# Attention with a quantised linear tail: projection turns moved between halves, and the tail's loads moved behind a shift

**Profile.** The page is one execution under the profiler, slowest core; times in us unless marked ns, Lnnn a source line. Parts: engine busy times, 40 slices in busy tenths (PEclk is TensorE's granted clock), DMA queues, the critical chain, the costliest instruction groups (busy, mean ns, idle before and its releaser), DMA issues.

```text
span 725.9 us, 15859 instructions
## 1 busy us (share of the span) xinstructions
PE 655.5 (90%) x6205; PEld 179.4 (25%) x6205; DVE 647.9 (89%) x829; ACT 607.0 (84%) x1137; POOL 223.4 (31%) x370
## 2 busy tenths in 40 slices
PE   8888899999999999999898999999899998999931
PEld 2312222322222222323221232322222222222220
DVE  5689799899999899999997999999999999994287
ACT  5668798899998888899897988899899988899900
POOL 4941611220111416350340516350241113511413
PEclk9969999999999999999999999999999999999965
DMA  4164003342061012352061103342062000000401
GB/s 91 43 168 98 3 17 103 103 104 61 16 151 49 17 35 71 104 103 60 16 160 40 46 3 103 103 103 61 16 137 62 17 17 3 16 17 17 124 23 29
DMA packets 35734, 45.53 MB, mean 63 GB/s; under 512 B 7774, under 2 KB 17893, under 8 KB 35660
## 3 DMA queue, kind: packets, MB, share of 16 engines
q1 hardware_dynamic: 35084, 44.38, 23.4%
q10 hardware_dynamic: 576, 0.14, 0.1%
HBM read 21.77 MB, written 22.74 MB: 61 GB/s over the span
## 4 chain that ended last, share of the span: by engine, by line
DVE 57%; PE 36%; POOL 3%; issue 2%; DMA 2%; ACT 1%; SPq 0%; POOLq 0%; DVEq 0%; ACTq 0%
DVE neg_max L991 49%; PE psum L626 14%; PE psum L572 12%; PE psum L609 2%; PE psum L643 2%; DVE stats L1037 1%; PE psum L663 1%; DMA shift_scratch<-shift_turned 1%; PE psum L652 1%; PE psum L683 1%; DVE amax L1060 1%; PE psum L691 1%; POOL res L1491 1%; ACT probs L944 1%; DMA q_stack<-shift_scratch 1%
## 5 line engine op out<-in xcount | busy, mean ns | idle before, releaser
L991 DVE TENSOR_REDUCE neg_max<-psum 128x1 f32<-128x1024 f32 x488 | 564.4, 1211 | 29.4 <-PE psum L572 27.5
L944 ACT ACTIVATE probs<-psum 128x512 f32<-128x512 f32 x1024 | 547.0, 602 | 45.7 <-PE psum L609 37.7
L572 PE MATMUL psum<-k_stack,q_stack 51*128 51x512 bf16 x976 | 297.4, 385 | 35.3 <-DVE neg_max L991 22.1
L626 PE MATMUL psum<-probs,v_stage 128*32 128x256 f32 (+1 forms) x3808 | 321.1, 409 | 0.7 <-ACT probs L944 0.6
L609 PE MATMUL psum<-q_stack,k_stack 53*128 53x512 bf16 x1024 | 314.4, 385 | 0.1
L626 PEld LDWEIGHTS psum<-probs,v_stage 128*32 128x32 f32 x3808 | 75.1, 108 | 192.6 <-ACT probs L944 151.7
L572 PEld LDWEIGHTS psum<-k_stack,q_stack 51*128 51x128 bf16 x976 | 54.5, 94 | 258.2 <-DVE neg_max L991 211.7
L1346 POOL TENSOR_TENSOR shift_parts<-neg_max,zeros 128x16 bf16<-128x16 f32 x31 | 6.9, 222 | 335.3 <-DVE neg_max L991 335.1
L609 PEld LDWEIGHTS psum<-q_stack,k_stack 53*128 53x128 bf16 x1024 | 62.3, 94 | 21.4 <-ACT probs L944 16.6
L1374 POOL TENSOR_TENSOR v_stage<-v_full,bias_all 128x32 f32<-128x32 f32 x128 | 27.4, 255 | 0.0
L857 ACT ACTIVATE rest<-psum 128x1024 bf16<-128x1024 bf16 (+2 forms) x6 | 4.4, 739 | 26.0 <-PE psum L674 26.0
(11 more groups left out here) (123 smaller groups left out, 364.3 us busy)
## 6 DMA issues: line engine op xcount, KB each, us to landing
head_outputs<-heads_sb SPq DMA_DIRECT2D x32, 256.0 KB, 2.0
q_stack<-query_rows SPq DMA_DIRECT2D x30, 192.0 KB, 4.2
k_stack<-key_rows_scratch SPq DMA_DIRECT2D x30, 192.0 KB, 5.4
query_rows<-q_parts SPq DMA_DIRECT2D x18, 256.0 KB
key_rows_scratch<-k_parts SPq DMA_DIRECT2D x18, 256.0 KB
x_res<-in_x SPq DMA_DIRECT2D x4, 512.0 KB, 7.1
xT<-in_xt SPq DMA_DIRECT2D x3, 512.0 KB, 6.8
numer<-head_outputs SPq DMA_DIRECT2D x3, 512.0 KB, 5.0
```

Of the source, the lines that this page charges most:

```text
L572: mm = nc.tensor.matmul(max_slot(k)[:, kh, :], q_stack[rows, slot, head // 2, q0:q0 + 128], k_stack[rows, slot, head // 2, kh * 512:(kh + ...
L626: mm = nc.tensor.matmul(head_sum[32 * head:32 * head + VW, cols], v_stage[:, slot, kt, head, :], probs[:, HPS * (kt // 2) + head, kt % 2, ...
L944: nc.scalar.activation(probs[:, k, n, :], ring(b, h, "exp", 2 * k + n), ACT.Exp)\
L991: nc.vector.tensor_reduce(neg_max[:, h % 2, column:column + 1], max_slot(k), op=ALU.max, axis=AX.XY, negate=True).then_inc(max_taken, 1)
```

**Starting point.**

| what | before |
|---|---|
| median of 3 runs (lowest, highest) | 725.95 us (724.65, 728.66) |
| the profiled execution, its time and its span | 727.73 us, 725.9 us |
| VectorE busy | 647.9 us, 89% |
| TensorE busy (matmul) | 655.5 us, 90% |
| ScalarE busy | 607.0 us, 84% |
| chain that ended last, by engine | DVE 57%, PE 36% |
| line of the chain with the largest share | maximum reduction of VectorE, L991, 49% |
| one projection matmul, 128x512, L643 | 0.644 us median, 32 of them |
| idle of VectorE at the two turns of the second half, third batch | 0.94 and 0.73 us |
| idle of VectorE at the second turn of the fourth half, second and third batch | 0.73 and 0.73 us |
| idle of VectorE at the first turn of the fifth half, second and third batch | 0.60 and 0.60 us |
| idle of VectorE in the first units of the second half, third batch | 1.15, 0.75 and 0.52 us |
| 128x1024 maximum reductions, 16 in a row, fourth batch | 18.38 us |

**Computes.**

```python
# x: (4, 1024, 128), 16 heads of 8
q, k, v = proj(Wq, bq), proj(Wk, bk), proj(Wv, bv)
scores = einsum('bqhd,bkhd->bhqk', q, k) / sqrt(8) + alibi_bias
out = einsum('bhqk,bkhd->bqhd', softmax(scores), v).reshape(B, L, D)
x = layernorm(x + einsum('bld,ed->ble', out, Wo) + bo)
x_q, w_q = mxfp4_pseudo_quant(x, delta_act), mxfp4_pseudo_quant(weight, delta_w)
x = layernorm(x + einsum('bsd,od->bso', x_q, w_q) + bias)
```

**Modification.** The units of the own turns, so far 6 and 12 in every half, are set for each half: 1 and 4 in the fourth and eighth half, 1 and 12 in the fifth. The query projection of the next batch stays in the second half for the first batch only; for batches 3 and 4 it is done in the eighth half two batches ahead (in batches 1 and 2), and the load of x for it moves from the first half of the batch before to the sixth half of the one before that. In the first half the two loads of the tail (the sums and the numerators of the heads) are issued behind the transfers of the second half's shift instead of ahead of them, and the reciprocal of the sums moves from unit 15 of the first half to unit 4 of the second.

```diff
@@ -114,14 +114,18 @@
 
 
 EXPS = 2 * PAIRS
-OWN_AT = (6, 12)
-OWN_TURNS = len(OWN_AT)
+OWN_AT = ((6, 12), (6, 12), (6, 12), (1, 4), (1, 12), (6, 12), (6, 12), (1, 4))
+
+
+def own_at(b, h):
+
+    return OWN_AT[h]
 
 
 def own_work(b, h, n):
 
     first, last = b == 0, b == B - 1
-    return (False, not last, not first or n == 0, not last, not last, not first and n == 0, not first, False)[h]
+    return (False, first, not first or n == 0, not last, not last, not first and n == 0, not first, b + 2 < B)[h]
 
 
 def turns_in_order():
@@ -131,8 +135,8 @@
             for k in range(PAIRS):
                 yield b, h, "exp", 2 * k
                 yield b, h, "exp", 2 * k + 1
-                if k in OWN_AT and own_work(b, h, OWN_AT.index(k)):
-                    yield b, h, "own", OWN_AT.index(k)
+                if k in own_at(b, h) and own_work(b, h, own_at(b, h).index(k)):
+                    yield b, h, "own", own_at(b, h).index(k)
 
 
 TURNS = list(turns_in_order())
@@ -514,8 +518,10 @@
             def batch_row(b, first, last):
                 nb, tb = b + 1, b - 1
                 for h in range(HALVES):
-                    if h == 0 and not last:
+                    if h == 0 and first:
                         load_x(nb)
+                    if h == 5 and b + 2 < B:
+                        load_x(b + 2)
                     if h == 0 and not first:
                         load_stack(b, SLOTS - 1)
                         load_residual(tb, tb, ALL)
@@ -523,7 +529,6 @@
                         save_heads(b, h - 1)
                     elif not first:
                         save_heads(tb, HALVES - 1)
-                        load_heads(tb, tb, ALL)
                     if h == 1 and not first:
                         spread_inverse(tb, tb)
                     if h == 3 and not last:
@@ -543,6 +548,8 @@
                         load_early_heads()
                     if h < HALVES - 1:
                         place_shift(b, h + 1)
+                        if h == 0 and not first:
+                            load_heads(tb, tb, ALL)
                     elif not last:
                         place_shift(nb, 0)
                     if h == HALVES - 1 and not first:
@@ -593,6 +600,8 @@
                     pe.wait_ge(wf_turned, 1)
                 elif h == 2:
                     pe.wait_ge(o_copied, 2 * tb + n + 1)
+                elif h == 7:
+                    pe.wait_ge(q_copied, 2 * (b + 2) + n + 1)
                 elif h == 3:
                     pe.wait_ge(k_copied, 2 * nb + n + 1)
                 elif h == 4:
@@ -787,13 +796,15 @@
                             weigh_values(b, h, 0, None)
                         if k > 5:
                             weigh_values(b, h, (k - 4) // 2, k % 2)
-                        if k in OWN_AT:
-                            n = OWN_AT.index(k)
+                        if k in own_at(b, h):
+                            n = own_at(b, h).index(k)
                             if own_work(b, h, n):
                                 dst, half = ring(b, h, "own", n), (n * KT // 2, (n + 1) * KT // 2)
                                 wait_bank((b, h, "own", n))
                                 if h == 1:
                                     project(nb, dst, n, 0, q_ready)
+                                if h == 7:
+                                    project(b + 2, dst, n, 0, q_ready)
                                 if h == 2 and first:
                                     turn_weights(dst)
                                 if h == 2 and not first:
@@ -948,12 +959,14 @@
                             copy_heads(b, h - 1)
                         if k == 3 and h == 0 and not first:
                             copy_heads(tb, HALVES - 1)
-                        if k in OWN_AT:
-                            n = OWN_AT.index(k)
+                        if k in own_at(b, h):
+                            n = own_at(b, h).index(k)
                             if own_work(b, h, n):
                                 src = ring(b, h, "own", n)
                                 if h == 1:
                                     copy_q(nb, src, n)
+                                if h == 7:
+                                    copy_q(b + 2, src, n)
                                 if h == 2 and first:
                                     copy_weights(src)
                                 if h == 2 and not first:
@@ -1265,7 +1278,7 @@
                         if first and (h, k) == (1, 8):
                             round_weights()
                         if not first:
-                            if (h, k) == (0, 15):
+                            if (h, k) == (1, 4):
                                 invert_sums(tb, all_tiles)
 
                             if h in (3, 7) and k < 4:
```

**Outcome.** The kernel now needs 0.77% less time.

The kernel after took 722.75 us (median of 8 runs) against 726.39 us before (median of 8 runs taken beside it). The ratio after to before is 0.9923, with a 95% interval of 0.9897 to 0.9949: 0.8% faster, about 5.6 us, and at the ends of the interval 3.7 and 7.5 us. The two medians alone lie 3.6 us apart, at the lower end. Of all executions behind this document one, of the kernel with only the reciprocal moved, took 2511.14 us and is left out of its ratio as a slow run.

What follows compares the result with a forecast made beforehand. The prediction took TensorE and VectorE together to bound the halves; 725.95 - 4.3 (turns) - 2.4 (shift) + 1.5 (new waits) gave about 720.7 us, range 716.5 to 725.5 us.

Steps and rivals of the forecast that it cites:

- Turns at units 1 and 4 beside statistics are hidden: Fourth and eighth halves: TensorE turns of about 0.75 us each, at units where VectorE has statistics, expected to cause no wait.
- the 2.0 us of room that was counted: Units with VectorE statistics: TensorE has about 0.37 us free in each of four, a little less in the next two.
- All moved turns together give 4.3 us: Fourth, fifth, second and eighth halves: gains of 1.5, 1.2 and 3.3 us, less 1.7 us in the first batch's eighth half.
- The tail's two loads (sums and numerators of the batch before), put behind the shift (the maxima that pass through DRAM), give another 2.4 us: Third batch's shift: with the loads behind, it lands in time and most of VectorE's 2.4 us loss goes.
- The reciprocal costs its 0.94 us either way: Reciprocal of the sums, moved from the first half to the second: its cost of 0.94 us stays the same.
- 1.5 us of new waits: Loss of about 1.5 us: x's load ahead of the sixth half's stack loads, inverse sums' load closer to the next shift.

**Why the prediction was right in its time, and where its terms were not.**

The main cause of the measured gain is that projection turns of TensorE no longer hold up VectorE: they stand in units in which VectorE has work beside its maximum reduction. With only the turns moved, and the loads and the reciprocal left as they were, the kernel ran at 0.9907 of the time before (0.9873 to 0.9940), as fast as with the whole change (0.9923, 0.9897 to 0.9949). With the whole change but all turns at units 6 and 12, it was at 0.9962 (0.9937 to 0.9987), and a comparison of the traces stretch by stretch put 3.9 us back at the turns.

Point by point:

- *Turns at units 1 and 4 beside statistics are hidden.* Right. VectorE's units of 1.51 us leave TensorE room against plain ones of 1.14 us. In the fourth halves of batches 2 and 3 no reduction beside the statistics shows a wait, and those stretches last 21.41 us both before, with one of the fourth half's own turns in them, and after, with two; the fifth halves fell from 21.49 to 20.41 and 20.37 us. In the second batch's eighth half two query turns cost 0.16 us together. Without statistics, in the first batch, the same two cost 1.6 us (18.41 to 20.00), as forecast with 1.7. The working had a turn at about 0.75 us, read from VectorE's waits; TensorE is busy with one for 1.12 to 1.13 us, so two of them are 2.3 us, more than the 2.0 us of room that was counted. They were hidden even so; the sizes behind that step, not its outcome, were off.
- *All moved turns together give 4.3 us.* The mechanism was right, the size a little small: 4.7 us in the stretches of the run with only the turns moved, if the late shift is left out. I had taken a turn at its visible wait, but a bare turn shows a second wait of 0.25 us some units later; the two query turns of a second half came to 2.05 us, not 1.67. The key and value turns went the other way: 1.08 and 1.11 us in the two fifth halves, 2.2 us in all where 2.7 us was forecast.
- *The tail's two loads (sums and numerators of the batch before), put behind the shift (the maxima that pass through DRAM), give another 2.4 us.* This is the step that failed, as a sure term. One late shift in one trace was taken for a part of every run. It was real there and cost 3.07 us. But with the tail's loads still ahead of the shift and only the turns moved no shift was late in the trace, and the time was that of the whole change. Of nine first halves with a tail in three traces with the loads ahead, one was late by 3.07 us and one by 0.55 us; of twelve in four traces with the loads behind, none. That is an average of (3.07 + 0.55) / 3 = 1.2 us a run, from three traces, and it fits the order as the remedy. The load of x belongs to it: both late ones are among the four halves in which it stood at the head of the queue and the numerators' load came 2.0 to 3.5 us ahead of the shift's write; in the five halves without it that distance was 4.1 us or more and nothing was late. The whole change takes away both possible causes, the load of x in batches 2 and 3 and the place of the two loads, so the term need not be the order's alone. No run tried the load of x alone, and the kernel with the loads and the reciprocal moved (0.9961, 0.9934 to 0.9988) can't be told by its time from the one with only the reciprocal moved (0.9982, 0.9954 to 1.0010). How much each gives stays open.
- *The reciprocal costs its 0.94 us either way.* Wrong. With only the reciprocal moved from unit 15 to unit 4 of the next half, the second batch's second half fell from 20.15 to 19.37 us: at unit 15 its room was gone by the next turn, at unit 4 it hides most of the turn at unit 6 (wait 0.29 us for 0.94). In the whole change there is no query turn left for it to hide in the second halves of batches 2 and 3, and it is worth 0.13 us a half (19.12 to 18.99). So it is the same mechanism as the main one, used up once.
- *1.5 us of new waits.* The inverse sums' load, though nearer to the next shift, made no shift late. The load of x ahead of the sixth half's stack loads did less than 1.5 us in the profile after, but not nothing in every trace. The shift it could delay is that of the first batch's seventh half, which was late in all seven traces. Without this load it took 2.74 to 3.11 us from write to load and the half 19.14 to 19.49 us; with it, 3.30 us and 19.51 us in the whole change, 2.53 and 18.82 with only the turns moved, and 4.15 and 21.96 with all turns at units 6 and 12, 2.8 us more than before. One loss of 2.8 us in three traces is 0.9 us a run, so the term had a reason, but three traces can't show that this load is the cause.

The total, 720.7 us forecast for 722.75 measured, came out well partly by luck, because errors met: the shift's term was too large for a regular run (2.4 us for about 1.2), the turns' term too small (4.3 for 4.7), and the allowance of 1.5 us for new waits stood against 0.37 us in the profile after.

The profiled executions differ by 7.1 us of span, more than the timed gain, because the profile before holds the late shift of 3.07 us. The profile after has a loss of its own that the one before has not, 1.2 us, told in the last section.

**What to carry to other kernels.**

Where two engines run in step, an extra turn of one is free only in the units in which the other is the slower; so list the units where the one engine (here VectorE) has extra work, put the other's (here TensorE's) extra turns there, and check with a stretch that has the turns but not the extra work. A short piece of the first engine's work is room to be spent: here it hid most of a turn from two units ahead (a wait of 0.29 us for 0.94), and nothing from seven units ahead. A wait that one trace shows once, in one of several like stretches, is a chance with a price, not a term; compare the like stretches of the same trace, and of several runs, before it goes into a sum.

**What the runs showed of the hardware.**

**TensorE's clock can fall in a half where it waits for VectorE.** In the kernel after, the third batch's eighth half has statistics but no own turn. The busy times by stretch (us, then busy of PE, PEld, DVE, ACT, POOL with counts, then granted clock, DMA share, GB/s) first in the second batch's fourth half with its turns, and then there:

```profile
265.20:269.00 3.80, 3.80 (x36) 1.04 (x33) 3.74 (x10) 3.05 (x7) 0.00 (x0) 1.00 0.00 0
...
505.60:510.30 4.70, 3.35 (x36) 0.66 (x28) 4.70 (x11) 4.48 (x9) 0.00 (x0) 1.00 0.04 14
510.30:514.50 4.20, 4.18 (x24) 0.60 (x24) 3.68 (x13) 1.89 (x5) 0.00 (x0) 0.59 0.14 51
```

In the same half of the kernel before the clock did not fall:

```profile
513.70:517.00 3.30, 2.85 (x34) 0.63 (x29) 3.30 (x9) 3.08 (x7) 0.00 (x0) 1.00 0.02 5
517.00:521.60 4.60, 3.42 (x30) 0.68 (x32) 4.57 (x15) 3.60 (x7) 0.00 (x0) 1.00 0.15 57
```

With the turns TensorE was busy all through and the granted clock was 1.00. Without them it was busy 3.35 of 4.70 us, and then the granted clock fell to 0.59 on average, mostly the lower level, 1.2 GHz for 2.4. VectorE, the slower of the two up to there, then waits for TensorE, as its timeline shows:

```profile
514.08 5.75 DVE L1004 TENSOR_REDUCE neg_max<-psum 128x1 f32<-128x1024 f32 x5 [0.49 <-PE psum L579]
```

The stretch took 21.54 us in place of 20.94; the same happened in batch 4's fourth half (21.85 for 21.24). The eighth half of the third batch lost its clock so in two of the seven traces, the fourth half of the fourth batch in one. The Trainium skill, TensorE: Matmul & The Clock Gate, section "What's actually happening", says that a block of hardware sets the array's clock by how busy it has been recently. The fall after 3.35 of 4.70 us busy fits that, but the kernel before was busy 3.42 of 4.60 us in the same half and kept 1.00, so the busy time of these few units alone doesn't tell which execution will lose its clock. Turns in such units may have a second use: in none of the seven traces did one of the halves with turns at units 1 and 4 beside statistics lose its clock. That this is due to the turns was not tried.

**A small write to DRAM can take twice its usual time.** The shift's write was confirmed, so that the load behind it could be issued, after 1.97 us in the median of the 32 shifts of the kernel before, and after 4.26 us in the one whose write was issued 2.0 us behind the 512 KB load of the numerators. With that load 2.6 us ahead it took 2.58 us, and with 3.5 us or more never over 2.0 us. The Trainium skill, DMA: Bandwidth & Descriptors, section "Latency and other measured facts", puts the access latency of HBM at 0.2 us on average and 2 us at high load, and calls it the main part of a transfer's fixed cost; 2.3 us more in the late shift is of that size; that the load's traffic is the cause is argued from the order of the issues. The late landing was followed by a slower clock: TensorE, after its 2.36 us of standing, was granted 0.62 from 387.0 to 391.5 us, which fits the 3.07 us that the stretch lost.

**The start scatters by 3 to 4 us.** In all seven traces TensorE was busy 2.7 us of the five between 20 and 25 us. From 25 to 35 us it was granted 1.00 in four of them, 0.66 in the kernel after, and 0.53 and 0.54 in two of the experiments (all turns at units 6 and 12, only the reciprocal moved). The first shift was turned at 37.2 to 37.6 us in the four, at 38.11, and at 40.49 and 40.41 us. At unit 10 of the first batch's third half the first five lay between 102.2 and 102.7 us again and the last two at 106.4 and 106.6 us. What sets this was not tried. It is nearly as large as the gain, and it is why the stretches of the traces, not the spans, carry the reading here.
